# Routed attention run as steps of the dense attention's batches, instead of behind them

**Profile.** One profiled execution on the slowest core, in us unless ns is written; L12 is line 12 of the kernel. 1 busy time (PEld: TensorE's weight loads), 2 busy tenths in 40 slices (PEclk: granted clock), 3 DMA queues, 4 the chain that ended last, 5 costly groups with the idle time before them and its releaser, 6 DMA issues.

```text
span 620.2 us, 10326 instructions
## 1 busy us (share of the span) xinstructions
PE 465.1 (75%) x2671; PEld 252.5 (41%) x2671; DVE 345.7 (56%) x1308; ACT 279.3 (45%) x700; POOL 221.1 (36%) x221
## 2 busy tenths in 40 slices
PE   3778698687679999979587878770588899778725
PEld 2345354353344443446322222220465666548312
DVE  3542533435306777843289999978855633741223
ACT  1553463655513100023399999984134443513400
POOL 3334233332403000011299999955153424100100
PEclk9979989799778988989989999996599999868555
DMA  9920100000023000003420000000000000000062
GB/s 259 403 74 1 50 0 25 25 0 0 1 60 84 0 0 0 2 25 94 140 64 0 1 0 0 0 0 1 2 1 1 2 2 1 1 1 1 1 118 59
DMA packets 11323, 23.20 MB, mean 37 GB/s; under 512 B 2116, under 2 KB 9189, under 8 KB 10565
## 3 DMA queue, kind: packets, MB, share of 16 engines
q1 hardware_dynamic: 10276, 21.25, 11.4%
q10 hardware_dynamic: 1008, 1.53, 0.8%
HBM read 20.91 MB, written 1.86 MB: 37 GB/s over the span
## 4 chain that ended last, share of the span: by engine, by line
issue 34%; PE 30%; POOL 14%; DVE 9%; ACT 9%; DMA 2%; POOLq 1%; DVEq 1%; ACTq 0%; SPq 0%
POOL H L1284 6%; ACT H L1255 5%; POOL score_sb L167 4%; PE front L1565 4%; PE bank L1198 3%; PE front L1638 3%; PE bank L1219 2%; PE front L1579 2%; PE bank L1960 1%; PE front L1190 1%; DVE weighed L1362 1%; PE front L1522 1%; DMA region<-z_rows 1%; POOL KBD L541 1%; DVE ROTB L1748 1%
## 5 line engine op out<-in xcount | busy, mean ns | idle before, releaser
L1255 ACT ACTIVATE H<-H 128x1792 f32<-128x1792 f32 x68 | 108.0, 1681 | 4.0 <-DVE H L1284 4.0
L1284 POOL TENSOR_TENSOR H<-TT,FT 128x784 f32 x68 | 100.2, 1497 | 22.9 <-issue 21.6
L1219 PE MATMUL bank<-H,w_rep 128*32 128x448 f32 x544 | 66.8, 565 | 27.2 <-ACT H L1255 25.8
L1284 DVE TENSOR_TENSOR H<-TT,front 128x1008 f32 x69 | 81.2, 1200 | 10.0 <-issue 5.0
L167 POOL TENSOR_TENSOR score_sb<-score_sb,recip_sb 112x500 f32<-112x500 f32 (+1 forms) x36 | 34.7, 970 | 97.0 <-DVE recip_sb L145 97.0
L176 ACT ACTIVATE score_sb<-score_sb,max_sb 112x125 f32<-112x125 f32 (+1 forms) x136 | 52.1, 386 | 20.1 <-DVE max_sb L140 19.9
L483 POOL TENSOR_TENSOR rstd<-var_eps 112x2 f32<-112x2 f32 x16 | 11.3, 707 | 137.4 <-DVE var_eps L454 119.0
L100 PE MATMUL bank<-consts,score_sb 112*125 112x112 f32 (+1 forms) x136 | 26.9, 327 | 24.0 <-POOL score_sb L167 24.0
L133 DVE CUSTOM_DVE_ANT_0 score_sb<-bank,MB 112x125 f32<-112x125 f32 x128 | 29.3, 284 | 24.4 <-issue 24.4
L634 PE MATMUL bank<-KBD,QT 128*112 128x500 f32 x64 | 38.6, 698 | 2.3 <-DVE max_sb L133 2.0
L100 PEld LDWEIGHTS bank<-consts,score_sb 112*125 112x125 f32 (+1 forms) x136 | 21.5, 220 | 43.3 <-POOL score_sb L167 37.8
(11 more groups left out here) (251 smaller groups left out, 865.0 us busy)
## 6 DMA issues: line engine op xcount, KB each, us to landing
region<-in_ctxT SPq DMA_DIRECT2D x16, 375.0 KB, 3.6
region<-rows_dram SPq DMA_DIRECT2D x2, 1312.5 KB, 8.9
region<-in_weT SPq DMA_DIRECT2D x1, 2048.0 KB
wqkv<-in_wqkv SPq DMA_DIRECT2D x1, 1536.0 KB, 14.8
wqkvm<-in_wqkvm SPq DMA_DIRECT2D x1, 1536.0 KB, 14.6
qmask_i<-in_qmask SPq DMA_DIRECT2D x1, 1312.5 KB, 8.3
z_rows<-region SPq DMA_DIRECT2D x2, 448.0 KB, 3.2
region<-z_rows SPq DMA_DIRECT2D x8, 112.0 KB
```

The source lines that it names most:

```text
L1219: last = pe.matmul(ps[4 + v][32 * q:32 * q + 32, 0:4 * T], w1_rep[:, e, :], H[v][:, e, 4 * q:4 * q + 4, :].rearrange("p k t -> p (k t)"), ...
L1255: act.activation(h, h, ACT.Tanh).then_inc(c_tanh, 1)
L1284: eng.tensor_tensor(H[v][:, e, lo:lo + n, :], t, f, ALU.add).then_inc(done, 1)
```

**Timings so far.**

| quantity | value |
|---|---|
| median of 3 runs | 624.26 us (622.92 to 624.82) |
| profiled execution | 621.93 us, span 620.2 us |
| granted TensorE clock, mean over the span | 0.882 of full speed |
| busy: TensorE, VectorE, ScalarE, GpSimd | 75%, 56%, 45%, 36% of the span |
| chain that ended last: waiting for nothing shown, TensorE, GpSimd, VectorE, ScalarE | 34%, 30%, 14%, 9%, 9% |

**Task.**

```python
scores = einsum('bth,hn->bnt', X, router_w)          # routed branch
idx = sort(top_k(scores, T // 8))                    # 14 tokens for each batch and head
gates = sigmoid(scores at idx)
Q, K, V = split(einsum('bnkh,hnd->bnkd', X at idx, wqkv))
Q, K = rope(Q, idx), rope(K, idx)
att = where(idx[q] >= idx[k], Q @ K.T / sqrt(64), -inf)
AV = softmax(att) @ V * gates
routed = scatter(AV to rows idx) @ wo
Q, K, V = split(einsum('bth,hnd->bntd', X, wqkv_d))  # dense branch, causal, rope of positions 0..111
dense = (softmax(causal(rope(Q) @ rope(K).T / sqrt(64))) @ V) @ wo_d
x = x + tanh(g_ffn[1]) * (routed + dense)            # X = layernorm(x)
```

**Patch.**

- The steps of the routed stage are placed between the steps of the dense batches: columns in batch 1, angles and gathered tokens in 2, queries, keys and values in 3, their transposes in 4, scores in 5, probabilities and values in 6, output products in 7. Scores of a later batch wait until a routed step has given its banks free.
- All four pairs are normalized and transposed in the first batch. The router then makes the scores of all batches and heads at once in 64 partitions (batch and head), by products with a weight tile that is zero elsewhere, and the picking takes one instruction for all batches where it took eight.
- The columns of positions, gates and rows come from products with masks of heads and batches, instead of transposes and one-hot products.
- The rows' one-hot matrices are made ahead on GpSimd; the last products go to four banks, two batches in each, and two batches are added and stored at a time.

```diff
-        SC = sb("SC", [NH, B, T])
+        SC = sb("SC", [B * NH, T])
...
+            def make_route():
+
+                pe.wait_ge(d_zeroed, 2)
+                pe.wait_ge(d_xt_taken, PAIRS)
+                pe.wait_ge(scores_taken, 4)
+                for b in range(B):
+                    for c in range(DC):
+                        last = pe.matmul(ps[4][0:B * NH, 0:T], wr_at[:, c, (B - 1 - b) * NH:(2 * B - 1 - b) * NH],
+                                         XT2[b // 2][:, c, (b % 2) * T:(b % 2 + 1) * T],
+                                         start=(b == 0 and c == 0), stop=(b == B - 1 and c == DC - 1))
+                last.then_inc(d_r_full, 1)
 
...
+                if b == 2:
+                    pe.wait_ge(d_r_taken, 1)
+                if b == 3:
+                    pe.wait_ge(o_cols_taken, 1)
+                    pe.wait_ge(o_pos_taken, 2)
+                if b == 4:
+                    pe.wait_ge(o_g_taken, 4)
+                if b == 5:
+                    pe.wait_ge(o_qkv_taken, 4)
+                if b == 6:
+                    pe.wait_ge(o_a_taken, 2)
+                if b == 7:
+                    pe.wait_ge(o_max, 2)
...
+            def make_columns():
+
+                pe.wait_ge(scores_taken, 6)
+                pe.wait_ge(o_picked, 2)
+                pe.matmul(ps[4][0:T, 0:NH], IDXB[:, :, :].rearrange("p b j -> p (b j)"), of_head[:, :], start=True, stop=True)
+                pe.matmul(ps[4][0:T, NH:2 * NH], VALB[:, :, :].rearrange("p b j -> p (b j)"), of_head[:, :],
+                          start=True, stop=True)
+                pe.matmul(ps[4][0:T, 2 * NH:2 * NH + B], IDXN[:, :, :].rearrange("p n j -> p (n j)"), of_batch[:, :],
+                          start=True, stop=True).then_inc(o_cols_full, 1)
+                pe.wait_ge(o_bd, 1)
+                for k in range(2):
+                    pe.matmul(ps[5 + k][0:T, 0:4 * T], const("ones", B * NH)[:, 0:T],
+                              BD[:, 4 * k:4 * k + 4, :].rearrange("p n r -> p (n r)"), start=True, stop=True)\
+                      .then_inc(o_pos_full, 1)
+
+            def make_angles():
+
+                pe.wait_ge(o_onehot, 1)
+                pe.wait_ge(x_updated, 3 * B + 2)
+                for n in range(NH):
+                    last = pe.matmul(ps[1][0:T, n * 2 * ROT:(n + 1) * 2 * ROT], OH[:, n, :, :].rearrange("p b j -> p (b j)"),
+                                     consts[0:T, CONST["cos"][0]:CONST["sin"][1]], start=True, stop=True)
+                last.then_inc(o_cs_full, 1)
+
+            def gather():
+
+                pe.wait_ge(scores_taken, 8)
+                for turn in range(4):
+                    c, half = turn // 2, turn % 2
+                    for b in range(4):
+                        last = pe.matmul(ps[4 + turn][:, b * T:(b + 1) * T], XNA[:, 4 * half + b, c * 128:(c + 1) * 128],
+                                         OH[:, :, 4 * half + b, :], start=True, stop=True)
+                    last.then_inc(o_g_full, 1)
+
+            def make_qkv():
+
+                pe.wait_ge(scores_taken, 10)
+                pe.wait_ge(o_g_taken, 4)
+                for turn in range(4):
+                    for k in range(2):
+                        n = 2 * turn + k
+                        for c in range(DC):
+                            last = pe.matmul(ps[4 + turn][0:T, k * 3 * HP:(k + 1) * 3 * HP],
+                                             XG[:, c, n, :, :].rearrange("p b j -> p (b j)"), wqkvm[:, c, n, :],
+                                             start=(c == 0), stop=(c == DC - 1))
+                    last.then_inc(o_qkv_full, 1)
+
+            def turn_qk():
+
+                pe.wait_ge(scores_taken, 12)
+                pe.wait_ge(o_roped, 1)
+                for k in range(2):
+                    for q in range(4):
+                        last = pe.transpose(ps[4 + k][:, q * T:(q + 1) * T],
+                                            QKm[:, k, 2 * q:2 * q + 2, :].rearrange("p h d -> p (h d)"), ident[0:T, 0:T])
+                    last.then_inc(o_a_full, 1)
+
+            def token_scores(g):
+
+                if g == 0:
+                    pe.wait_ge(d_v_taken, B)
+                    pe.wait_ge(o_a_taken, 2)
+                else:
+                    pe.wait_ge(scores_taken, 14)
+                for k in range(2):
+                    last = pe.matmul(ps[4 * g][0:T, k * 2 * T:(k + 1) * 2 * T], QTm[:, 2 * g + k, :], KBDm[:, 2 * g + k, :],
+                                     start=True, stop=True)
+                last.then_inc(o_s_full, 1)
+
+            def turn_token_probs(g):
+
+                pe.wait_ge(o_probs, g + 1)
+                if g == 1:
+                    pe.wait_ge(scores_taken, 16)
+                for h in range(4):
+                    last = pe.transpose((ps[0], ps[5])[g][0:T, h * T:(h + 1) * T], SM[:, 4 * g + h, :], ident[0:T, 0:T])
+                last.then_inc(o_t_full, 1)
+
+            def token_values(g):
+
+                pe.wait_ge(o_t_taken, g + 1)
+                pair_values(pe, ps[6], Vm, PT[:, g, :], 4 * g, 4).then_inc(o_v_full, 1)
+
+            def make_z():
+
+                pe.wait_ge(o_o_taken, 1)
+                for turn in range(4):
+                    for k, n in enumerate(z_heads(turn)):
+                        r = 64 * (n % 2)
+                        last = pe.matmul(z_bank(turn)[0:T, k * D:(k + 1) * D], OM[r:r + 64, (n // 2) * T:(n // 2 + 1) * T],
+                                         wom[r:r + 64, n // 2, :], start=True, stop=True)
+                    last.then_inc(o_z_full, 1)
+
...
+            make_scores(0)
+            turn_xn(1)
+            make_block(1, 0)
+            make_block(1, 1)
+            turn_xn(2)
+
+            make_scores(1)
+            turn_probs(0, 0)
+            make_block(1, 2)
+            make_values(0, 0)
+            turn_xn(3)
+            turn_probs(0, 1)
+            make_block(1, 3)
+            make_values(0, 1)
+            make_v(1, 0)
+            make_route()
+            project(0)
+            make_v(1, 1)
+
+            for b in range(1, B):
                 p = b // 2 + 1 + b % 2
                 if b + 1 < B:
                     make_scores(b + 1)
+                turn_probs(b, 0)
+                if p < PAIRS:
                     make_block(p, 0 if b % 2 else 3)
+                if b == 5:
+                    token_scores(0)
+                if b == 7:
+                    make_z()
+                make_values(b, 0)
+                turn_probs(b, 1)
+                if p < PAIRS:
                     if b % 2:
                         make_block(p, 1)
                     else:
                         make_v(p, 0)
+                if b == 6:
+                    turn_token_probs(0)
+                make_values(b, 1)
+                if b == 1:
+                    make_columns()
+                if b == 2:
+                    make_angles()
+                    gather()
+                if b == 3:
+                    make_qkv()
+                if b == 4:
+                    turn_qk()
+                if b == 5:
+                    token_scores(1)
+                if b == 6:
+                    turn_token_probs(1)
+                    for g in range(2):
+                        token_values(g)
+                if p < PAIRS:
+                    if b % 2:
+                        make_block(p, 2)
+                    else:
+                        make_v(p, 1)
+                project(b)
+
+            pe.wait_ge(x_updated, 4 * B)
+            pe.wait_ge(o_z_in, 16 * NH)
+            for p in range(PAIRS):
+                pe.wait_ge(o_row, 2 * p + 2)
+                for u in range(2):
+                    b = 2 * p + u
+                    last = pe.matmul(final_bank(p)[0:T, u * D:(u + 1) * D], OHR[:, b, :], Z2[:, b, :], start=True, stop=True)
+                last.then_inc(o_y_full, 1)
+
...
+            for p in range(1, PAIRS, 2):
+                act.wait_ge(x_updated, 4 * B + 2 * p + 2)
+                act.dma_start(out[2 * p:2 * p + 2, :, :].rearrange("b t d -> t b d"), X[:, 2 * p:2 * p + 2, :])\
+                   .then_inc(stored, 16)
...
+            def pick_tokens():
+
+                dve.wait_ge(d_r_taken, 1)
+                dve.memset(scratch[:, :], 0.0)
+                link(dve, dve.max(top[:, 0:8], SC[:, :]))
+                link(dve, dve.match_replace(rest[:, :], top[:, 0:8], SC[:, :], LOWEST))
+                link(dve, dve.max(top[:, 8:16], rest[:, :]))
+                dve.max_index(top_i[:, 0:8], top[:, 0:8], SC[:, :])
+                link(dve, dve.max_index(top_i[:, 8:16], top[:, 8:16], rest[:, :]))
+                link(dve, dve.tensor_copy(IDX[:, :], top_i[:, 0:KSEL]))
+                batches = of_batch[:, :].unsqueeze(2).to_broadcast([B * NH, B, KSEL])
+                heads = of_head[:, :].unsqueeze(2).to_broadcast([B * NH, NH, KSEL])
+                idx = IDX[:, :].unsqueeze(1)
```

(220 more changed lines are left out.)

470 lines of the change are left out of this document (172 added, 298 removed).

**After the run.** The edit saved 4.6% of the run time.

The changed kernel takes 594.66 us (592.97 to 597.38, 4 runs) against 623.59 us before (4 runs): a ratio of 0.9541, 95% interval 0.9500 to 0.9583. Some executions of a kernel run longer at a lower granted clock; the ratios and intervals here leave them out, while the medians and ranges are over all executions. The profiled execution took 592.97 us, the fastest of the four, with a span of 590.9.

What follows compares the result with a forecast made beforehand. Dense batches keep TensorE about five sixths busy, then the serial routed chain stands alone for 36.6 us. Last products 28 us earlier plus 3 us at the end give 31 to 32 us saved: 592 us, range 582 to 604.

Steps and rivals of the forecast that it cites:

- The routed chain would vanish as a stage: After the dense batches, 550.9 to 587.5 us: moving the routed steps into the batches takes 36.6 us off the end.
- It would add 23 us of TensorE work to the batches: Dense batches: the routed steps' TensorE work, 28 us busy at 0.84 of the clock, is some 23 at full clock.
- Half of 17 us of idle time would take 8 us of it: Batches, 455 to 551 us: TensorE's idle time absorbs 8 us, so batches grow about 15 us, ending near 566.
- The store and the reading back would overlap 5 us of the last batch: Output products, store and reading back: begin at 561, some 5 us before the last batch ends, taking 16 us, not 17.9.
- the forecast's 577: Predicted start of the last products, in us, instead of 605.3: 28 us earlier.
- The end would take 11.6 us instead of 14.9: Last products to the end: with rows marked ahead, four times 2.06, one wider addition (0.9) and the store (2.5).
- Waits for banks and program order might slow the batches: Batches: picking and exponentials delay the following batch, scores wait for banks; 9 us of idle time left for that.
- the sum of 31.6: Whole block: last products starting 28 us earlier plus 3 us from a shorter end, given as 31 to 32 us.

**Why the prediction was right.**

592 us with a range of 582 to 604 was forecast, and 594.66 came. The main cause of the measured 28.9 us is the place of the routed steps. With all of them put back behind the last batch and all else of the change kept, the kernel takes 616.75 us; with only the output products put back behind it, 601.27; as changed, 594.66 (588.30 to 597.42 when measured again). So the steps up to the values gain 15.5 us by standing in the batches, and the output products gain another 6.6 by starting inside the last one (the timed intervals of these two kernels overlap; the traces, from the first transposes to the end, show 6.4). The last rows in pairs are worth 5.2 us: that part alone, put into the kernel before, takes it from 622.6 to 617.38. These add up to 27.3 us; what is left for the cheaper steps is 0.6 us by the medians and 2.5 by the lengths of the stages, not clear of noise.

The 15.5 us of place have two sources. In the traces of the kernels with all routed steps and with only the output products behind the last batch, batches and routed chain shrink by 16.8 us: 9.2 are busy time of TensorE, which does the same work at a granted clock of 0.94 in the batches instead of 0.68 in the chain, and 7.6 are idle time.

Point by point:

- **The routed chain would vanish as a stage.** Right. It took 36.6 us alone; put back behind the batches it took 35.3.
- **It would add 23 us of TensorE work to the batches.** Nearly: TensorE is busy 112.26 instead of 92.66 us there, 19.6 more, the output products included. The forecast took 28 us of busy time at the 0.84 of one stretch; over all of the chain it was 28.71 us at 0.69, which makes 19.8 at full clock.
- **Half of 17 us of idle time would take 8 us of it.** This step failed. Idle time in the batches was 17.0 us and is 17.9 us, and the batches grew by 20.5 us, not by 15. The waits of TensorE in the kernel before, 455 to 551 us (total, times, longest):

```profile
PE front L1565 <- DVE ROTB L1748: 5.9, 6, 1.7
PE front L1522 <- ACT probsT_sb L1707: 5.2, 8, 0.9
PE front L1579 <- DVE ROTB L1748: 2.1, 3, 0.7
PE front L1638 <- ACT O L1714: 1.9, 3, 0.6
```

and in the changed kernel, 455 to 573.5 us:

```profile
PE front L1449 <- ACT probsT_sb L1833: 7.0, 5, 2.4
PE front L1555 <- DVE ROTB L1972: 3.0, 3, 1.5
PE front L1541 <- DVE ROTB L1972: 2.1, 4, 1.4
PE front L1521 <- DVE XNA L485: 1.9, 1, 1.9
PE front L1606 <- POOL score_sb L2181: 0.9, 1, 0.9
PE front L1628 <- ACT O L1840: 0.6, 1, 0.6
```

The nearly unchanged sum hides several movements. Routed products did fill waits of the projection for ScalarE's copy of the values (O), 1.9 us in three and now 0.6 in one: in batches 5 and 6 they stand between values and projection, and the wait is gone; in batch 7 nothing stands between, and 0.6 us remain. The waits for VectorE's rotations (ROTB) fell from 8.0 to 5.1 us, but not by routed products: with all routed steps behind the last batch they were 3.9. Against this, waits for copied probabilities are fewer but longer, 7.0 us, and one for normalized rows, one for GpSimd and one of 0.5 us for a routed rotation are new. The added products mostly stand where TensorE had work ready: making the routed queries, keys and values three times in batch 3 made the batches 10.8 us longer for 11.35 us of TensorE work.
- **The store and the reading back would overlap 5 us of the last batch, with 16 us from the first output product to the returned rows.** Right in kind: 14.9 us, and the products start 7.5 us before the last dense addition is done. This made up part of what the batches took more: counted from the first transposes, the last products begin 137.6 us later, where the forecast's 577 implied 135.8.
- **The end would take 11.6 us instead of 14.9.** It takes 10.0. Pairing removed the waits, as forecast (one batch at a time again: 14.8). The size was off because the forecast kept TensorE at half clock, 2.06 us for the four instructions of two batches. In the kernel before the granted clock was 0.50 from 605 us to the end, that is 1.2 GHz, with waits for VectorE between the products; in the changed kernel the products run in one piece behind an idle stretch of 7.4 us, and on the chain eight instructions take 3.72 us, then four 1.46 and four 0.88. The last four by themselves take 1.03 us, half of 2.06, as at 2.4 GHz:

```profile
585.88 1.03 PE L1799 MATMUL front<-region,XG 112*112 112x256 f32 x4
```

  The Trainium skill, "TensorE: Matmul & The Clock Gate", section "Part 1", says that "the default state is throttled, and activity releases the throttle"; this trace agrees, since the products start slow behind the idle stretch and the last ones run fast. Why the products with waits between them stayed at 0.50 to the end was not tested.
- **Waits for banks and program order might slow the batches.** Program order did; waits for banks do not appear in the lists above. On ScalarE four routed exponentials (eight instructions) stand ahead of a copy of probabilities in batch 6, and TensorE waits 1.43 us for that copy; before the next such copy a VectorE instruction that mostly takes 0.17 us took 1.48, beside GpSimd's work on the routed probabilities, and TensorE waits 2.38. Such waits were at most 0.9 us in the kernel before. Idle time in the batches is 15.6 us with all routed steps behind them and 18.1 with all but the output products inside. What stretched the VectorE instruction was not tested. First the chain, then TensorE's instructions behind the two waits:

```profile
552.45 1.50 ACT POSB L1891 x8
555.02 1.48 DVE max_sb L1996
...
554.51 0.60 PE L1449 MATMUL front<-probsT_sb,V 112*64 112x112 f32 x8 [1.43 <-ACT probsT_sb L1833]
558.60 1.01 PE L1449 MATMUL front<-probsT_sb,V 112*64 112x112 f32 x8 [2.38 <-ACT probsT_sb L1833]
```

The terms were off by +5.5 us (the batches), about -3.7 (a shorter overlapped way) and -1.6 (the end), so the sum of 31.6 fits the measured 31.4 us of this block better than its largest term deserved. That is luck: too much idle time counted as filled was set off by an overlap and an end that came out shorter. Of the 2.7 us by which the time stands above the forecast, some 2 belong to the earlier blocks, which ended 2.1 us later in this profile than in the one before; in the profiles of other kernels with the same earlier code they ended at 442.7 to 448.3 us, so this is spread between executions.

The cheaper steps moved little. Picking all tokens of all batches at once took VectorE some 2.5 us where it took 12 (MAX8 on 8 and on 64 partitions: 0.25 and 0.27 us each), yet the kernel with these steps and without the overlap is only 0.6 us faster than the kernel before with the paired rows alone. The picking had run beside other work and was on no chain that ended last.

**What to carry to other kernels.**

A chain in which one step at a time hands from engine to engine is worth moving into a neighbouring stage that has work for all of them: here 36.6 us standing alone, at a granted clock of 0.69, became 20.5 us more of the stage. Price the move by the busy time that it adds on the busiest engine at full clock, and count idle time there as filled only where the new work stands at the very wait. Set against it what the new steps put ahead of the next batch on the other engines. Start a round trip through DRAM before the last independent work, and do in one piece what is left behind it.

**What the runs showed of the hardware.**

- The last sixteen products took 8.17 us at a granted clock of 0.50 when marking and additions stood between them; in one piece they took 6.04 at 0.67 in the changed kernel and 5.41 at 0.82 with the rows in pairs alone. What makes the difference between 0.67 and 0.82 is not shown.
- The same routed steps kept TensorE busy for 25.13 us at 0.68 standing alone, and added 16 us to the batches' busy time at 0.94.
- A VectorE instruction on 112x4 elements that mostly takes 0.17 us took 1.48 while GpSimd worked beside it; the cause is open.
- VectorE's MAX8 and FIND_INDEX8 over 112 elements take the same time on 64 partitions as on 8 (0.27 and 0.26 us against 0.25 and 0.26).
- From the first output product to the returned rows it took 14.9, 15.4 and 15.8 us in three kernels, whether other engines worked beside it or not.
